# The negated mean times the reciprocal root of two layer norms, on GpSimd instead of VectorE

**Profiler page.** How to read it: one execution, slowest core, us unless ns; L and a number is a source line. 1 busy time by engine, 2 the same in 40 slices (tenths; PEclk the granted TensorE clock), 3 DMA queues, 4 the chain that set the end, 5 groups by cost and what they waited for, 6 DMA issues and landing times.

```text
span 876.9 us, 12646 instructions
## 1 busy us (share of the span) xinstructions
PE 742.9 (85%) x4036; PEld 554.9 (63%) x4036; DVE 693.2 (79%) x1027; ACT 450.0 (51%) x959; POOL 618.2 (71%) x420
## 2 busy tenths in 40 slices
PE   3376633998899979997998879997999799998997
PEld 2132222887578846886586747885688468847883
DVE  4899899988997999889986899899979877632221
ACT  5768735762567446664665356744665343301110
POOL 3588967888698968799798668797989775650000
PEclk8597866999999989999999889999999899998999
DMA  8466746896469654886388435965587656722420
GB/s 307 157 219 206 240 128 192 260 349 209 121 167 281 190 156 123 241 300 179 90 238 263 139 114 163 284 224 163 141 255 231 162 149 177 246 73 97 144 73 24
DMA packets 58789, 163.85 MB, mean 187 GB/s; under 512 B 6864, under 2 KB 7248, under 8 KB 58720
## 3 DMA queue, kind: packets, MB, share of 16 engines
q1 hardware_dynamic: 33808, 72.28, 24.0%
q10 hardware_dynamic: 17856, 65.02, 22.3%
q0 software_dynamic: 7056, 25.69, 15.5%
HBM read 124.43 MB, written 12.85 MB: 157 GB/s over the span
## 4 chain that ended last, share of the span: by engine, by line
PE 42%; DVE 23%; issue 14%; POOL 10%; ACT 7%; DMA 2%; SPq 0%; DVEq 0%; ACTq 0%; POOLq 0%
PE ps L511 23%; PE ps L491 14%; POOL st L842 6%; DVE st L1050 5%; DVE st L1031 4%; DVE st L1045 4%; DVE ps L957 2%; ACT ps_da L686 2%; PE ps L415 2%; PE ps L443 1%; DMA brow<-bc_rows 1%; POOL st L849 1%; POOL acc L860 1%; PE ps L429 1%; DVE gu L1100 1%
## 5 line engine op out<-in xcount | busy, mean ns | idle before, releaser
L842 POOL TENSOR_TENSOR st<-st,crow 128x1024 f32<-128x1024 f32 x128 | 310.8, 2430 | 80.4 <-DVE st L1050 75.4
L511 PE MATMUL ps<-xhigh,whigh 128*128 128x256 f32 x1024 | 325.3, 318 | 30.8 <-DVE gu L1100 17.0
L686 ACT ACTIVATE ps_da<-delta,decay 128x255 f32<-128x255 f32 (+1 forms) x512 | 220.9, 468 | 181.5 <-DVE st L1050 97.4
L511 PE MATMUL ps<-xlow,whigh 128*128 128x256 f32 x1024 | 294.0, 287 | 2.6 <-issue 2.6
L511 PE MATMUL ps<-xhigh,wlow 128*128 128x256 f32 x1024 | 294.2, 287 | 0.0
L491 PE MATMUL ps<-wd,gu 128*128 128x512 f32 x512 | 242.9, 605 | 21.8 <-DVE x L1106 18.1
L511 PEld LDWEIGHTS ps<-xhigh,whigh 128*128 128x128 f32 x1024 | 199.1, 194 | 55.6 <-issue 31.3
L511 PEld LDWEIGHTS ps<-xlow,whigh 128*128 128x128 f32 x1024 | 199.1, 194 | 16.8 <-issue 16.5
L511 PEld LDWEIGHTS ps<-xhigh,wlow 128*128 128x128 f32 x1024 | 198.9, 194 | 2.7 <-issue 2.7
L1050 DVE TENSOR_TENSOR_SCAN st<-ps_da,carry,st 128x256 f32<-128x256 f32 x256 | 175.3, 733 | 2.2 <-DVE st L1031 1.7
L1031 DVE TENSOR_TENSOR st<-ps_du,brow 128x1024 f32<-128x1024 f32 x128 | 154.6, 1208 | 9.2 <-issue 6.7
(11 more groups left out here) (89 smaller groups left out, 593.5 us busy)
## 6 DMA issues: line engine op xcount, KB each, us to landing
wlow<-low_parts ACTq DMA_DIRECT2D x124, 512.0 KB, 4.8
acc<-st POOLq DMA_DIRECT2D x49, 512.0 KB, 6.5
brow<-bc_rows SPq DMA_DIRECT2D x64, 256.0 KB, 5.4
crow<-bc_rows SPq DMA_DIRECT2D x64, 256.0 KB, 4.1
xch<-in_x SPq DMA_DIRECT2D x4, 1024.0 KB, 10.2
wd<-in_w_gu SPq DMA_DIRECT2D x8, 512.0 KB, 8.8
low_parts<-wd SPq DMA_DIRECT2D x8, 512.0 KB, 5.2
x<-in_x SPq DMA_DIRECT2D x8, 512.0 KB, 7.2
```

What stands on the lines that cost most here:

```text
L511: mm = nc.tensor.matmul(bank[:, i * L:(i + 1) * L], weights, data[:, k, :], start=(k == 0 and m == 0), stop=(k == DT - 1 and m == 2))
L686: a = nc.scalar.activation(ps_da[i][:, e, 1 - h:], delta[h][:, et, 1 - h:], ACT.Exp, scale=decay[:, et, n:n + 1])
L842: nc.gpsimd.tensor_tensor(s[:], s[:], crow[n // 2 % 2][:, n % 2:n % 2 + 1, :].broadcast_to([P, ET, L]), ALU.mult).then_inc(scaled, 1)
```

**Starting point.**

| | before |
|---|---|
| measured, median of 3 | 876.45 us |
| profiled execution: its time | 878.67 us |
| profiled execution: span | 876.9 us |
| TensorE matmul busy | 742.9 us (85%) |
| VectorE busy | 693.2 us (79%) |
| GpSimd busy | 618.2 us (71%) |
| ScalarE busy | 450.0 us (51%) |
| chain that ended last | TensorE 42%, VectorE 23%, issue 14%, GpSimd 10%, ScalarE 7% |

**Task.**

```python
def _layernorm(x, axis=-1, eps=1e-05):
    m = jnp.mean(x, axis=axis, keepdims=True)
    v = jnp.var(x, axis=axis, keepdims=True)
    return (x - m) / jnp.sqrt(v + eps)
...
def step(state, xs):
    d_t, B_t, C_t, u_t = xs
    dA = jnp.exp(d_t[..., None] * A)
    state = state * dA + (d_t * u_t)[..., None] * B_t[:, None, :]
    y_t = jnp.einsum('ben,bn->be', state, C_t)
    return (state, y_t)
...
y = y + D[None, :, None] * u
y = y * jax.nn.silu(z)
...
x = x + _L0_xattn_ref(ctx_1024, _layernorm(x, axis=-1), ...)
x = x + _L0_ffn_ref(_layernorm(x, axis=-1), L0_ffn_w_gate, L0_ffn_w_up, L0_ffn_w_down)
```

**Change tried.** GpSimd, after the sum with epsilon, multiplies the mean by a tile of minus ones, takes the power as before, and multiplies the negated mean by the result. VectorE's two functions for this product and their slots are gone.

```diff
-SHIFT_Y_SLOTS = (4, 3, 4, 4)
-SHIFT_Z_SLOT = 4
...
+        minus = sb("minus", [P, ET])
...
                 nc.gpsimd.tensor_tensor(zr[:], zmv[:, :, 1], epsilon[:], ALU.add).then_inc(rstd_step, 1)
-                pool.wait_ge(rstd_step, 2 * b + 1)
+                nc.gpsimd.tensor_tensor(znb[:], zmv[:, :, 0], minus[:], ALU.mult).then_inc(rstd_step, 1)
+                pool.wait_ge(rstd_step, 3 * b + 2)
                 nc.gpsimd.tensor_tensor(zr[:], zr[:], neghalf[:], ALU.pow).then_inc(rstd_step, 1)
+                pool.wait_ge(rstd_step, 3 * b + 3)
+                nc.gpsimd.tensor_tensor(znb[:], znb[:], zr[:], ALU.mult).then_inc(znb_ready, 1)
...
                 nc.gpsimd.tensor_tensor(yr[:], ymv[:, :, 1], epsilon[:, 0:TT], ALU.add).then_inc(yrstd_step, 1)
-                pool.wait_ge(yrstd_step, 2 * v + 1)
+                nc.gpsimd.tensor_tensor(ynb[:], ymv[:, :, 0], minus[:, 0:TT], ALU.mult).then_inc(yrstd_step, 1)
+                pool.wait_ge(yrstd_step, 3 * v + 2)
                 nc.gpsimd.tensor_tensor(yr[:], yr[:], neghalf[:, 0:TT], ALU.pow).then_inc(yrstd_step, 1)
+                pool.wait_ge(yrstd_step, 3 * v + 3)
+                nc.gpsimd.tensor_tensor(ynb[:], ynb[:], yr[:], ALU.mult).then_inc(ynb_ready, 1)
...
+            pool.memset(minus[:], -1.0).then_inc(consts_made, 1)
...
-            def shift_z(b):
-
-                dve.wait_ge(rstd_step, 2 * (b + 1))
-                nc.vector.scalar_tensor_tensor(znb[:], zmv[:, :, 0], -1.0, zr[:], ALU.mult, ALU.mult).then_inc(znb_ready, 1)
...
-            def shift_y(v):
-                dve.wait_ge(yrstd_step, 2 * (v + 1))
-                nc.vector.scalar_tensor_tensor(ynb[:], ymv[:, :, 0], -1.0, yr[:], ALU.mult, ALU.mult).then_inc(ynb_ready, 1)
```

More of the change, by code:

```diff
@@ L520, in _ @@
             project_dt(0, 1)
-            pe.wait_ge(consts_made, 5)
+            pe.wait_ge(consts_made, 6)
             def unit(b, h, inside):
@@ L884, in _ @@
             pool.memset(ones[:], 1.0).then_inc(consts_made, 1)
+            pool.memset(minus[:], -1.0).then_inc(consts_made, 1)
             pool.memset(ident[:], 0.0).then_inc(consts_made, 1)
-            pool.wait_ge(consts_made, 4)
+            pool.wait_ge(consts_made, 5)
             pool.affine_select(out=ident[:], in_=ident[:], compare_op=ALU.not_equal, fill=1.0, base=0,
@@ L1117, in _ @@
                 split_low(tile)
-            shift_z(0)
             first_step_u(0)
@@ L1144, in unit @@
                         stats_y(u - 1, 1 - h)
-                    if turns and n == SHIFT_Y_SLOTS[phase(u, inside)]:
-                        shift_y(u - 1)
                     for i in range(2):
@@ L1154, in unit @@
                             take_low(u - 1, t)
-                    if scans and h == 0 and (inside or u > 0) and n == SHIFT_Z_SLOT:
-                        shift_z(b)
                     if prepares and n == SILU_U_SLOT:
```

**After the run.** Run time went down by 0.79%.

The changed kernel takes 868.45 us (median of 7 runs, 867.57 to 871.45), the kernel before 874.35 us beside it (7 runs, 871.94 to 879.55): ratio 0.9921, 95% interval 0.9892 to 0.9950. That is 5.9 us less. The profiled executions differ by more, 876.9 to 866.6 us of span; that of before, 878.67 us, lay 4.3 us over its median.

A forecast was written before the change was run, and what follows sets the result against it. VectorE was taken to set the pace where the change acts. From 876.45 us, 7 us for VectorE's holds came off and 3 us for GpSimd went on, giving 872.5; predicted 872 us, 866 to 878 in 8 cases of 10.

The forecast's parts named there:

- the main cause: Around 317 us, VectorE's two-column row shift takes 2.85 us, not 0.15, ending with GpSimd's 2.66 us multiply; VectorE stands behind it.
- an earlier bias for ScalarE: ScalarE's normalization gets its bias before its slot comes, where it waited about 2.3 us; no separate term in the sum.
- The two holds on the chain: The two longest row shifts on VectorE, 2.77 and 2.72 us on the chain, count on the end with 5.5 us.
- GpSimd's price: Two more small GpSimd operations per shift, 0.6 us each shift, 7 us in all; 3 us counted, some falling in scan waits.
- The third long hold: The third long VectorE shift counts about 1.5 us, since TensorE's matmuls take the pace over soon after it.
- the hold of 2.31 us near the start: Early VectorE shifts, like the short ones, count nothing on the end.

**Why the prediction was right.**

It forecast 872 us (866 to 878), a small gain of about 4 us from 876.45; the kernel took 868.45 us against 874.35 beside it, 5.9 us less. The direction and the main cause were right. The gain came out about 2 us larger, and the one term that the runs show to be off is a cost put on GpSimd.

- **The main cause was named rightly.** The prediction said that the old shift, a two-column VectorE operation with two tiles of SBUF as inputs, is held until a 2.4 to 2.7 us multiply of GpSimd ends, and that VectorE, which sets the pace there, stands still meanwhile. It took 2.85, 2.81 and 2.38 us in units 3, 5 and 7 (of the eight, numbered 0 to 7) where an unheld one takes 0.15. With the shifts left on VectorE, in their old places, but as multiplies with one input tile and a scalar per partition, they took 0.2 us a column beside the same multiply and the kernel took 870.66 us against 877.34 beside it, 0.9937 of the kernel before (0.9911 to 0.9964); the change gives 0.9921 (0.9892 to 0.9950). So taking the holds away is enough for the gain, and GpSimd as the place of the product is not needed.
- **The number of operations does not explain it, and an earlier bias for ScalarE is not needed to.** With two-input operations that nobody reads added to the changed kernel, two of them held for 2.46 and 2.44 us, it took 870.58 us; with memsets in their places, 865.45 us on the same chip. The 5.1 us between them match the 4.9 us of holds. The one-input form has 32 operations in place of 12 and is no slower for it. An added gain from the earlier bias was not tested by itself. Against the changed kernel, timed on another occasion, the held version shows no rise (0.9917 and 0.9921 of the kernel before), and why both of these kernels came out lower than expected stays open.
- **The two holds on the chain were sized about right, by the stretches of the traces.** They were counted with 5.5 us. From before to after, the units that contain them became 2.85 and 1.62 us shorter, 4.5 us together, and the units where the shift was not held stayed within 0.1 us. Against the mean of the six traces without a hold there, before is 2.9 and 2.1 us longer.
- **GpSimd's price was the term that was mis-sized.** The prediction added up two mean durations and gaps to 0.6 us a norm and put 3 us of the 7 on the end. The small operations overlap: from the first to the next large operation a row norm takes 1.00 us before and 1.39 after, so 0.4 us. And no run shows it at the end: with the two new multiplies made twice the kernel took 868.04 us, no more than the changed one, though the interval (about 4 us to each side) would hide a small price. GpSimd's two longest sums of waits for scans fell from 113.1 to 98.0 us (75.4 + 37.7, and 63.7 + 34.3), so it had slack where it now works. Without that term the sum would have been 869.5 us.
- **The third long hold, and how the gain divides among the three, are open.** The third was counted with 1.5 us, since TensorE takes over soon after. In the profiled executions the stretch from unit 7 to the end became 5.33 us shorter, and before the change TensorE's clock stood at 0.50 (1.2 GHz) in it from 696 to 702 us. A 1.78 us hold put into that unit of the changed kernel cost nothing (868.47 us, and 869.97 without it), and the clock stayed at 1.00. The profiled execution of before was also 4.3 us slower than its median, so part of the 5.33 us may belong to that execution. Whole times do not add up to an answer: with the first two holds put back the kernel was still 6.8 us under the one before beside it, which would leave most of the gain to the third, while those two holds cost 5.1 us against the memsets. Kernels without a long row shift differ by 5.2 us on one occasion (865.45 to 870.66 us) for reasons that were not found.

The Trainium skill, in "SBUF — State Buffer", section "Who interferes with whom", says that a VectorE instruction with two SBUF inputs contends with a GpSimd instruction that reads SBUF, and one with at most one SBUF input, outside the two-port modes, does not. The traces agree on both: 2.85 us with two inputs, 0.19 to 0.21 us with one, 0.06 us for a memset, which has none.

**What to carry to other kernels.**

Look at the minimum and the maximum of small VectorE operations beside their mean: 0.15 and 2.85 us for the same two columns says that something holds it, and its end within 0.1 us of a GpSimd operation's end says what. This is the row of the kernel before, with the shortest, the median and the longest duration in ns:

```profile
L1078 DVE SCALAR_TENSOR_TENSOR ynb<-ymv,yr x8: 149/338/2850, 133.7 to 791.9; 128x2 f32<-128x2 f32 x8
```

A product of two small tiles can be taken out of this by moving it to an engine with slack, or, as well here, by giving one operand as a scalar per partition. Price what such an engine takes over by the trace's distance from the first of its operations to the next large one, and then by what its waits can take up, not by the sum of durations. Then ask whether the held engine sets the pace there: the hold of 2.31 us near the start, on the channel norm's shift, cost nothing that the traces show.

**What the runs showed of the hardware.**

- Among the large VectorE operations too, the one with two SBUF tiles varies: `u` times one plus `tmp` took from 1.20 to 2.69 us in the kernel before, and the product of `u` with a tile in PSUM, of the same 1,024 columns, 1.22 to 1.23 us.
- By these rows it matters where the inputs lie, and not which kind of instruction it is. The convolution taps are the same SCALAR_TENSOR_TENSOR as the old shift, with one tile in SBUF and one in PSUM, and they never took over 0.5 us; in the changed kernel four of them took 1.79 us from 316.48, across the start of GpSimd's multiply at 317.04. Rows of the kernel before (shortest, median, longest, in ns):

```profile
L957 DVE SCALAR_TENSOR_TENSOR ps<-xin,cw,ps x64: 464/484/491, 11.9 to 616.4; 128x256 f32<-128x256 f32 x64
L965 DVE SCALAR_TENSOR_TENSOR u<-tmp,u x7: 1199/1577/2693, 75.9 to 626.1; 128x1024 f32<-128x1024 f32 x7
```

- An earlier recorded start did not spare VectorE the hold. In the kernel before the shift's row starts at 316.99 us and GpSimd's multiply at 317.15, and the shift ends with the multiply at 319.8. The section "Who interferes with whom" of the Trainium skill's "SBUF — State Buffer" says that issue order decides who blocks; the rows' starts, 0.16 us apart, do not show that order.
- Small GpSimd operations that do not depend on one another start 0.15 us apart though each lasts 0.2 us (at 313.72, 313.87 and 314.02 us where the new multiplies were made twice).
